# Two attention stages on one core: by-query products dealt out by a model of bank times, values taken one key block at a time, and GpSimd's clearing placed around its addition

## The chip, the cores and the metric

The kernel runs on one core of a Trainium2 chip. The metric is the device time of one execution in microseconds. Before the change it is 3426.84 us, the median of three runs (3424.1 to 3428.99). The result is a whole two-layer model; the change touches only its two attention stages.

## The reference, cut to what matters

Two cross-attention blocks follow each other. B = 4, S = 1024 positions, D = 512, H = 16 heads of 32.

```python
def _L0(q, k, ...):                     # causal
    Q, K, V = q @ Wq.T + bq, k @ Wk.T + bk, k @ Wv.T + bv     # split into 16 heads
    scores = einsum('bhqd,bhkd->bhqk', Q_, K_) / D_HEAD ** 0.5
    scores = where(causal, scores, -1e9)
    att = einsum('bhqk,bhkd->bhqd', softmax(scores, -1), V_)
    att_h = layer_norm(att + q, ln_g, ln_b)
    return gelu(att_h @ W1.T + b1) @ W2.T + b2 + att_h
def _L1(query, key, value, ...):        # rotary, mask given (here nothing is masked)
    q, k = rope((query @ q_w + q_b)), rope((key @ k_w))
    attn = softmax(where(mask, -inf, einsum('bhnc,bhmc->bhnm', q, k) * SCALE), -1)
    return einsum('bhnm,bhmd->bhnd', attn, v) @ proj_w + proj_b + query
```

## The kernel before, in words

The program runs in stages: projections, the causal attention (`attend`, tag att0), the feed-forward part, a projection, the second attention (`attend`, tag att1, not causal), and the output projection. `attend` is one function with two shapes.

Heads are taken in quads of four (HQ = 4), so there are NQ = 16 quads. A quad's 1024 queries are two halves of 512. The scores are computed twice. First **by query** (`by_query`, L850): 128 queries against up to 512 keys into one of three PSUM banks `s_bank`; VectorE reduces the bank to a row maximum (L799). When all units of a half are reduced, TensorE transposes the maxima (a "turn"), VectorE negates them (L793), and SyncE copies them by DMA into a further row of `qs` (`put_maxima`, L632). Then **by key** (`by_key`, L871): 128 keys against up to 512 queries, with that further row, into one of three banks `t_bank`; ScalarE takes the exponential into `probs` (L768). A step g is one key block of one half, with four such products, one per head. In att1 a quad has 16 steps of 512 columns. In att0 it has 12, with 512, 384, 256, 128 columns (first half) and 512 five times, 384, 256, 128 (second half), and the by-query units have 128 to 512 columns.

The values follow: `values(g)` (L889) multiplies the four blocks of `probs` of step g with the values, each head in its own 32 columns of the array, into `acc`. GpSimd adds the `probs` of each pair of steps (L723), and `totals(pair)` (L901) multiplies that sum with ones into `total`, for the softmax sums. In att0 GpSimd also clears the part of `probs` that lies above the diagonal (`clear`, L709), for the steps g0 to g3 and g8 to g11 of a quad, before `values` reads it; where a by-query unit crosses the diagonal, TensorE adds the mask by a product with the 128x128 tile `above` (`mask_query`, L830).

TensorE runs one order written out by hand. One **loop** of it handles the eight by-key products of the next pair of steps, in groups of two: `scores((u, u + 1))` interleaves the by-query units that `ahead` lists for these two with the two by-key products, and adds the masks at the end of the group. A unit that crosses the diagonal, and a plain one behind it in its group, is announced to VectorE (`s_ready`) only then; a group that contains a turn is run unit by unit with the two by-key products last. Behind the eight come `values(2p)`, `values(2p + 1)` and `totals(p - 1)`. `ahead` is filled by columns alone: a unit is due when the columns done by query fall under a lead over those done by key. A product waits until its bank of three is read out (`s_free`, `exps`).

GpSimd's loop is `clear(g + 2)`, `clear(g + 3)`, then the addition of pair p, which waits for `values(2p + 1)` (`used`). ScalarE copies `acc` and `total` out at each end of a half. SyncE's queue loads the next quads and stores the maxima.

Of the kernel before, what the change touches and what calls it, by code (L numbers as in the profile page):

```python
# [17 lines left out]
P = 128  # L18
# [6 lines left out]
NCH = S // CH  # L25
HQ = 4
# [432 lines left out]
SBANKS, TBANKS = 3, 3  # L459
PROBS = 6  # L460
TURN_AFTER = 4
MARGIN = 8 * CH


def attend(nc, tag, q, k, v, att, sums, mask=None, scan=None):

    causal = mask is None
# [39 lines left out]
    first, done = 0, 0  # L507
    while done < size[0] + MARGIN:
        done += weight[first]
        first += 1  # L510
    ahead, at, cols = [], first, 0
    for u in range(HQ * N):
        cols += steps[u // HQ % NP][3]
        ramp = size[0] + MARGIN + (LEAD - MARGIN) * cols / size[0]
        mine = []
        while at < len(order) and done < min(cols + LEAD, ramp):
            mine.append(at)
            done += weight[at]
            at += 1
        ahead.append(mine)  # L520
    assert at == len(order)
    for half in range(HALVES):
        u = HQ * (half // NCH * NP + first_of_half[half % NCH])
        assert turn_at[half] < first + sum(map(len, ahead[:u + 1]))

    with ExitStack() as ctx:
# [56 lines left out]
        def half_of(g):  # L583
            return g // NP * NCH + steps[g % NP][0]

# [9 lines left out]

        def crosses(i):
            if not causal or order[i][1] == "turn":
                return False
            half, h, t, c, k0, w = order[i]
            return k0 <= (half % NCH * HT + t) * P < k0 + w  # L600
# [80 lines left out]
        def _(pool):  # L681
# [33 lines left out]
            for pair in range(N // 2):  # L715
                g = 2 * pair
                for x in (g + 2, g + 3):
                    if x < N:
                        clear(x)
# [3 lines left out]
                nc.gpsimd.tensor_tensor(to, to, probs[:, (g + 1) % PROBS, :, 0:w2], ALU.add).then_inc(added, 1)  # L723
                b, x = divmod(pair, QUADS * NP // 2)
# [100 lines left out]
        def _(pe):  # L825
# [31 lines left out]
            def mask_query(i, ready=1):  # L857
                half, h, t, c, k0, w = order[i]
                row = half % NCH * HT + t
                add_mask(s_bank[:, i % SBANKS, row * P - k0:(row + 1) * P - k0], identb[:, :], above[:, :]  # L860
                         ).then_inc(s_ready, ready)
# [43 lines left out]
            def scores(us, masked):  # L905
                units = [i for u in us for i in ahead[u]]
                if any(order[i][1] == "turn" for i in units) or len(units) > SBANKS:
                    groups = [([i], []) for i in units] + [([], us)]
                else:
                    groups = [(units, us)]  # L910
                for units, us in groups:
                    marked = [i for i in units if crosses(i)]
                    plain = [i for i in units if marked and i > marked[0] and not crosses(i)]
                    for x in range(max(len(units), len(us))):
                        for i in units[x:x + 1]:
                            by_query(i, masked, held=i in marked + plain)
                        for u in us[x:x + 1]:
                            by_key(u // HQ, u % HQ, masked)
                    for i in marked:
                        mask_query(i, 1 + len(plain) if i == marked[-1] else 1)  # L920

            def program(masked):
                for i in range(first):
                    by_query(i, masked, held=crosses(i))
                    if crosses(i):
                        mask_query(i)
                pe.wait_ge(row_ready, 1)
                for u in range(0, 2 * HQ, 2):
                    scores((u, u + 1), masked)
# [467 lines left out]
```

## Time and profile before

| what | value |
|---|---|
| median of three runs | 3426.84 us |
| the profiled execution, its own time | 3428.42 us |
| its span, first to last instruction | 3426.8 us |
| mean granted TensorE clock | 0.935 |
| TensorE (PE) busy | 3017.3 us, 88% |
| VectorE (DVE) busy | 1901.6 us, 55% |
| GpSimd (POOL) busy | 1561.3 us, 46% |
| ScalarE (ACT) busy | 1331.6 us, 39% |

Times in rows are microseconds, those in groups of instructions nanoseconds where marked. A row of the timeline has the start, the duration, the engine, the line, the operation, the tiles written and read, the shape and a count; the bracket at its end is the idle time before it and what ended that. Matmul durations overlap: the time that a product takes is read from the distance between the starts of neighbours. A row of the windows has the stretch, its length, the busy time and count of each engine, the granted TensorE clock as a share of full speed, and the share of the DMA engines. L12 is line 12 of the kernel.

### The profile page before, as it was taken

The page shows a single profiled execution, that of the slowest core. Times are in us where ns is not written, and L with a number is a line of the kernel's source. Part 1 is how long each engine was busy: PE and PEld are TensorE (multiplying, and loading weights), DVE is VectorE, ACT ScalarE, POOL GpSimd, SP SyncE. Part 2 cuts the span into 40 slices and gives each one's busy share as a digit, 9 for nine tenths or more (in the row PEclk, how much of TensorE's full clock was granted, in tenths as well). Part 3 has the DMA queues.
Part 4 walks back from the last instruction along what each step waited for, and adds up shares of the span by engine and source line. Part 5 has one row for each costly group of instructions (what it writes and reads, how often), then busy time and mean ns, then how long its engine had stood idle before and what let it go on. Part 6 is the DMA issues. An engine that isn't in the chain of part 4 may idle for free. (4 is left out here: it accounts for less than half of the span.)

```text
span 3426.8 us, 43494 instructions
## 1 busy us (share of the span) xinstructions
PE 3017.3 (88%) x15712; PEld 1957.8 (57%) x15712; DVE 1901.6 (55%) x3013; ACT 1331.6 (39%) x2357; POOL 1561.3 (46%) x704
## 2 busy tenths in 40 slices
PE   4999988999999953999999996748999999999957
PEld 3888865454455423888878785634444444444436
DVE  6565646555555526434434442866666666666523
ACT  1222213555555531222222222223666666666611
POOL 3223232554455542211222223536776876866655
PEclk8999997999999976999999998877999999999979
DMA  6565654444434223111111112546242424232059
GB/s 203 178 219 176 230 157 103 107 112 112 106 100 100 63 72 104 50 44 37 43 49 44 50 44 86 169 162 151 54 96 66 96 53 107 55 92 55 20 168 294
DMA packets 237151, 362.17 MB, mean 106 GB/s; under 512 B 19762, under 2 KB 127795, under 8 KB 236979
## 3 DMA queue, kind: packets, MB, share of 16 engines
q1 hardware_dynamic: 207346, 273.76, 29.0%
q0 software_dynamic: 19904, 68.73, 6.5%
q10 hardware_dynamic: 9728, 17.31, 1.4%
q8 instruction: 118, 1.93, 0.2%
q14 instruction: 55, 0.44, 0.0%
HBM read 240.71 MB, written 118.49 MB: 105 GB/s over the span
## 5 line engine op out<-in xcount | busy, mean ns | idle before, releaser
L768 ACT ACTIVATE att_probs<-att_t_bank 128x512 f32<-128x512 f32 (+3 forms) x1792 | 868.5, 558 | 608.2 <-PE att_t_bank L871 597.2
L723 POOL TENSOR_TENSOR att_probs<-att_probs 128x2048 f32<-128x2048 f32 (+1 forms) x224 | 885.3, 3953 | 458.5 <-PE att_acc L889 457.4
L850 PE MATMUL att_s_bank<-att_ks,att_qs 96*128 96x512 f32 (+3 forms) x1792 | 781.6, 448 | 116.0 <-DMA att_ks<-scratch_k1l 42.4
L799 DVE TENSOR_REDUCE att_row_max<-att_s_bank 128x1 f32<-128x512 f32 (+3 forms) x1024 | 635.1, 632 | 432.5 <-PE att_s_bank L850 314.4
L871 PE MATMUL att_t_bank<-att_qs,att_ks 97*128 97x512 f32 (+3 forms) x1792 | 660.1, 391 | 12.1 <-DMA att_qs<-att_neg_max 7.3
L850 PEld LDWEIGHTS att_s_bank<-att_ks,att_qs 96*128 96x128 f32 x1792 | 353.1, 197 | 501.3 <-issue 189.3
L799 DVE TENSOR_REDUCE att_unit_max<-att_s_bank 128x1 f32<-128x512 f32 (+3 forms) x768 | 471.7, 614 | 161.8 <-PE att_s_bank L830 157.3
L889 PE MATMUL att_acc<-att_probs,att_vs 128*32 128x512 f32 (+3 forms) x3584 | 402.3, 569 | 0.0
L871 PEld LDWEIGHTS att_t_bank<-att_qs,att_ks 97*128 97x128 f32 x1792 | 342.3, 194 | 81.0 <-ACT att_probs L768 38.3
L1247 DVE CAST ffn_g_hi<-ffn_gelu 128x512 fp32r<-128x512 f32 x128 | 85.3, 666 | 356.0 <-ACT ffn_gelu L1160 355.6
L1160 ACT ACTIVATE ffn_gelu<-ffn_hid,ffn_b 128x512 f32<-128x512 f32 x128 | 88.2, 689 | 420.3 <-PE ffn_hid L1280 420.2
L901 PE MATMUL att_total<-att_probs,att_ones 128*32 128x512 f32 (+1 forms) x1792 | 231.2, 589 | 8.4 <-POOL att_probs L723 8.4
L1280 PE MATMUL ffn_acc<-ffn_g_hi,ffn_w_hi 128*128 128x512 f32 x512 | 201.7, 394 | 28.5 <-DVE ffn_g_lo L1249 28.5
L264 POOL TENSOR_TENSOR proj_s_lo<-proj_raw,proj_s_hi 128x2048 fp32r<-128x2048 f32 x18 | 84.4, 4708 | 278.7 <-ACT proj_s_hi L315 278.7
L1280 PE MATMUL ffn_hid<-ffn_y_hi,ffn_w_hi 128*128 128x512 f32 x512 | 201.1, 393 | 11.1 <-POOL ffn_y_lo L1108 9.2
L889 PEld LDWEIGHTS att_acc<-att_probs,att_vs 128*32 128x32 f32 x3584 | 96.4, 112 | 187.9 <-issue 130.6
L1280 PE MATMUL ffn_hid<-ffn_y_hi,ffn_w_lo 128*128 128x512 f32 x512 | 200.5, 392 | 0.0
L1280 PE MATMUL ffn_acc<-ffn_g_lo,ffn_w_hi 128*128 128x512 f32 x512 | 200.3, 391 | 0.0
L1280 PE MATMUL ffn_acc<-ffn_g_hi,ffn_w_lo 128*128 128x512 f32 x512 | 200.2, 391 | 0.0
L1280 PE MATMUL ffn_hid<-ffn_y_lo,ffn_w_hi 128*128 128x512 f32 x512 | 200.0, 391 | 0.0
L443 PE MATMUL proj_bank<-proj_s_hi,proj_w_hi 128*128 128x512 f32 x384 | 152.0, 396 | 38.7 <-POOL proj_s_lo L264 25.8
L709 POOL TENSOR_SCALAR_AFFINE_SELECT att_probs<-att_probs 128x512 f32<-128x512 f32 x128 | 80.7, 637 | 169.5 <-ACT att_probs L768 169.5
(142 smaller groups left out, 4128.3 us busy)
## 6 DMA issues: line engine op xcount, KB each, us to landing
scratch_v<-proj_full SPq DMA_DIRECT2D x64, 256.0 KB
att_qs<-scratch_q0h SPq DMA_DIRECT2D x64, 256.0 KB, 6.6
att_ks<-scratch_k0h SPq DMA_DIRECT2D x32, 512.0 KB, 8.8
att_vs<-scratch_v SPq DMA_DIRECT2D x32, 512.0 KB, 4.7
scratch_att<-att_att_sb ACTq DMA_DIRECT2D x64, 256.0 KB, 3.4
att_qs<-scratch_q1h SPq DMA_DIRECT2D x64, 256.0 KB, 8.0
att_ks<-scratch_k1h SPq DMA_DIRECT2D x32, 512.0 KB, 10.1
q_raw<-scratch_x POOLq DMA_DIRECT2D x10, 1024.0 KB, 9.6
```

What stands on the lines that cost most here:

```text
L264: nc.gpsimd.tensor_tensor(s_lo[s][:, x % NCH, :, :], raw[s][:, x % COPIES, :, :], s_hi[s][:, x % NCH, :, :].bitcast(FP32), ALU.subtract).t ...
L443: last = nc.tensor.matmul(bank[:, g % NB, :], left, right, start=(n == 0), stop=(n == 3 * KT - 1))
L723: nc.gpsimd.tensor_tensor(to, to, probs[:, (g + 1) % PROBS, :, 0:w2], ALU.add).then_inc(added, 1)
L768: nc.scalar.activation(probs[:, g % PROBS, h, 0:w], t_bank[:, u % TBANKS, 0:w], ACT.Exp, scale=SCALE).then_inc(exps, 1)
L799: nc.vector.tensor_reduce(to[:, half % 2, h * HT + t:h * HT + t + 1], s_bank[:, i % SBANKS, 0:w], AX.X, ALU.max).then_inc(s_free, 1)
L850: last = nc.tensor.matmul(to[:, 0:w], qs[0:ROWS, n % RING, hf, h, t * P:(t + 1) * P], ks[0:ROWS, n % RING, h, k0:k0 + w], start=True, stop ...
L871: last = nc.tensor.matmul(to[:, 0:w], ks[0:ROWS + 1, n % RING, h, j * P:(j + 1) * P], qs[0:ROWS + 1, n % RING, hf, h, q0 - hf * CH:q0 - hf ...
L889: last = nc.tensor.matmul(acc[DH * h:DH * (h + 1), at:at + w], vs[:, n % 2, j, h * DH:(h + 1) * DH], probs[:, g % PROBS, h, 0:w], start=j ...
L901: last = nc.tensor.matmul(total[DH * h:DH * (h + 1), at:at + w], ones[:, :], probs[:, g % PROBS, h, 0:w], start=j == 0, stop=True, skip_gr ...
L1160: nc.scalar.activation(gelu[:, f % 2, :], hid[:, f % 2, :], ACT.Gelu, bias=b1[:, f:f + 1]).then_inc(gelu_ready[f % 2], 1)
L1247: nc.vector.tensor_copy(g_hi[:, s, :], gelu[:, s, :]).then_inc(g_hi_ready, 1)
L1280: last = nc.tensor.matmul(to, l, r, start=first and n == 0, stop=last_one and n == count - 1)
```

## The change

In `attend` alone, for both stages:

- `deal()` replaces the filling of `ahead`. It walks through TensorE's order with assumed durations of products, masks, drains and switches, and gives a by-key product at most two by-query units, as long as the lead is not full and the bank of the next unit is free within 100 ns by its count; units up to the turn that is due soon are forced. In att1 the list stays one unit per by-key product; only at a turn it changes from "turn, unit" to "turn" and two units at the next product. In att0 units move by a few products: three 128-column ones from the loop of the steps g0, g1 to that of g2, g3, and one or two inside the loops of g4 to g9. No unit is added or dropped.
- `scores(u)` works on one by-key product: its units first, each mask right behind its unit (or behind two that both cross), each unit announced by itself; then the by-key product.
- `values(2p)` runs behind the fifth by-key product of the loop and `values(2p + 1)` behind the eighth. `totals(p - 1)` stays behind `values(2p + 1)`.
- GpSimd's loop becomes `clear(g + 2)`, the addition of pair p, `clear(g + 3)`.

```diff
--- before.py
+++ after.py
@@ -458,8 +458,11 @@
 RING = 3
 SBANKS, TBANKS = 3, 3
 PROBS = 6
+VALUES_AFTER = (4, 7)
 TURN_AFTER = 4
 MARGIN = 8 * CH
+LATENCY, MASK, CHANGE = 300, 90, 350
+MOST, CALM = 2, 100
 
 
 def attend(nc, tag, q, k, v, att, sums, mask=None, scan=None):
@@ -504,24 +507,71 @@
 
     size = [sum(x[5] for x in units_of(hf)) for hf in range(NCH)]
     LEAD = max(size) + MARGIN
-    first, done = 0, 0
-    while done < size[0] + MARGIN:
-        done += weight[first]
-        first += 1
-    ahead, at, cols = [], first, 0
-    for u in range(HQ * N):
-        cols += steps[u // HQ % NP][3]
-        ramp = size[0] + MARGIN + (LEAD - MARGIN) * cols / size[0]
-        mine = []
-        while at < len(order) and done < min(cols + LEAD, ramp):
-            mine.append(at)
-            done += weight[at]
+    def crosses(i):
+        if not causal or order[i][1] == "turn":
+            return False
+        half, h, t, c, k0, w = order[i]
+        return k0 <= (half % NCH * HT + t) * P < k0 + w
+
+    def half_of(g):
+        return g // NP * NCH + steps[g % NP][0]
+
+    def product(w):
+        return max(65, 20 + w * 107 // 256)
+
+    def spread(w):
+        return w * 421 // 256
+
+    def drained(w):
+        return 90 + w
+
+    def deal():
+        now = vector = scalar = 0
+        s_empty, t_empty = [0] * len(order), []
+        before = []
+        at, lead = 0, 0
+
+        def unit(i):
+            nonlocal now, vector
+            w = weight[i] or P
+            now = max(now, s_empty[i - SBANKS] if i >= SBANKS else 0) + product(w) + (MASK if crosses(i) else 0)
+            vector = max(vector, now + LATENCY) + drained(w)
+            s_empty[i] = vector + 50
+
+        def patient(i, most):
+            return i < len(order) and max(s_empty[i - SBANKS], now) - now <= most
+
+        while lead < size[0] + MARGIN:
+            unit(at)
+            lead += weight[at]
             at += 1
-        ahead.append(mine)
-    assert at == len(order)
-    for half in range(HALVES):
-        u = HQ * (half // NCH * NP + first_of_half[half % NCH])
-        assert turn_at[half] < first + sum(map(len, ahead[:u + 1]))
+        first = at
+        for pair in range(-1, N // 2):
+            for x in range(2 * HQ):
+                u = 2 * HQ * (pair + 1) + x
+                if u < HQ * N:
+                    w = steps[u // HQ % NP][3]
+                    lead -= w
+                    due = turn_at[half_of(min(u // HQ + 1, N - 1))]
+                    mine = []
+                    while at < len(order) and (at <= due or lead < LEAD and len(mine) < MOST and patient(at, CALM)):
+                        unit(at)
+                        lead += weight[at]
+                        mine.append(at)
+                        at += 1
+                    before.append(mine)
+                    now = max(now, t_empty[u - TBANKS] if u >= TBANKS else 0) + product(w)
+                    scalar = max(scalar, now + LATENCY) + drained(w)
+                    t_empty.append(scalar + 50)
+                if pair >= 0 and x in VALUES_AFTER:
+                    now += CHANGE + spread(steps[(2 * pair + VALUES_AFTER.index(x)) % NP][3])
+            if pair >= 1:
+                now += spread(steps[2 * (pair - 1) % NP][3])
+        before[-1] += range(at, len(order))
+        return first, before
+
+    first, ahead = deal()
+    assert first + sum(map(len, ahead)) == len(order)
 
     with ExitStack() as ctx:
         m = Places(nc, ctx, tag)
@@ -580,9 +630,6 @@
         sum_stored = m.sems("sum_stored", 2)
         block = m.block()
 
-        def half_of(g):
-            return g // NP * NCH + steps[g % NP][0]
-
         def ends_half(g):
             return g % NP in last_of_half
 
@@ -592,12 +639,6 @@
 
         def diagonals(g):
             return sum(diagonal(x) for x in range(NP)) * (g // NP) + sum(diagonal(x) for x in range(g % NP + 1))
-
-        def crosses(i):
-            if not causal or order[i][1] == "turn":
-                return False
-            half, h, t, c, k0, w = order[i]
-            return k0 <= (half % NCH * HT + t) * P < k0 + w
 
         def starts_half(g):
             return g % NP in first_of_half
@@ -714,13 +755,14 @@
             clear(1)
             for pair in range(N // 2):
                 g = 2 * pair
-                for x in (g + 2, g + 3):
-                    if x < N:
-                        clear(x)
+                if g + 2 < N:
+                    clear(g + 2)
                 w, w2 = steps[g % NP][3], steps[(g + 1) % NP][3]
                 pool.wait_ge(used, g + 2)
                 to = probs[:, g % PROBS, :, w - w2:w]
                 nc.gpsimd.tensor_tensor(to, to, probs[:, (g + 1) % PROBS, :, 0:w2], ALU.add).then_inc(added, 1)
+                if g + 3 < N:
+                    clear(g + 3)
                 b, x = divmod(pair, QUADS * NP // 2)
                 if not causal and b + 1 < B and x % 2 == 1 and 0 <= x - 9 < 2 * KB:
                     addends(b + 1, (x - 9) // 2)
@@ -854,11 +896,11 @@
                 if not held:
                     last.then_inc(s_ready, 1)
 
-            def mask_query(i, ready=1):
+            def mask_query(i):
                 half, h, t, c, k0, w = order[i]
                 row = half % NCH * HT + t
                 add_mask(s_bank[:, i % SBANKS, row * P - k0:(row + 1) * P - k0], identb[:, :], above[:, :]
-                         ).then_inc(s_ready, ready)
+                         ).then_inc(s_ready, 1)
 
             def by_key(g, h, masked):
                 n, (hf, j, q0, w) = g // NP, steps[g % NP]
@@ -902,36 +944,33 @@
                                             start=j == 0, stop=True, skip_group_check=True)
                 last.then_inc(summed, 1)
 
-            def scores(us, masked):
-                units = [i for u in us for i in ahead[u]]
-                if any(order[i][1] == "turn" for i in units) or len(units) > SBANKS:
-                    groups = [([i], []) for i in units] + [([], us)]
-                else:
-                    groups = [(units, us)]
-                for units, us in groups:
-                    marked = [i for i in units if crosses(i)]
-                    plain = [i for i in units if marked and i > marked[0] and not crosses(i)]
-                    for x in range(max(len(units), len(us))):
-                        for i in units[x:x + 1]:
-                            by_query(i, masked, held=i in marked + plain)
-                        for u in us[x:x + 1]:
-                            by_key(u // HQ, u % HQ, masked)
-                    for i in marked:
-                        mask_query(i, 1 + len(plain) if i == marked[-1] else 1)
+            def units(which, masked):
+                which = list(which)
+                while which:
+                    two = which[:2] if crosses(which[0]) and crosses(which[1 if which[1:] else 0]) else which[:1]
+                    for i in two:
+                        by_query(i, masked, held=crosses(i))
+                    for i in two:
+                        if crosses(i):
+                            mask_query(i)
+                    which = which[len(two):]
+
+            def scores(u, masked):
+                units(ahead[u], masked)
+                by_key(u // HQ, u % HQ, masked)
 
             def program(masked):
-                for i in range(first):
-                    by_query(i, masked, held=crosses(i))
-                    if crosses(i):
-                        mask_query(i)
+                units(range(first), masked)
                 pe.wait_ge(row_ready, 1)
-                for u in range(0, 2 * HQ, 2):
-                    scores((u, u + 1), masked)
+                for u in range(2 * HQ):
+                    scores(u, masked)
                 for pair in range(N // 2):
-                    for u in range(2 * HQ * (pair + 1), min(2 * HQ * (pair + 2), HQ * N), 2):
-                        scores((u, u + 1), masked)
-                    values(2 * pair)
-                    values(2 * pair + 1)
+                    for x in range(2 * HQ):
+                        u = 2 * HQ * (pair + 1) + x
+                        if u < HQ * N:
+                            scores(u, masked)
+                        if x in VALUES_AFTER:
+                            values(2 * pair + VALUES_AFTER.index(x))
                     if pair:
                         totals(pair - 1)
                 totals(N // 2 - 1)
```

## Rows read from the trace of the kernel before

**Rows 1.** Windows (length; PE, PEld, DVE, ACT, POOL busy; clock; DMA): att0, att1.
```profile
533.00:1254.00 721.00, 663.79 (x4326) 352.62 (x4326) 386.84 (x791) 370.26 (x832) 376.48 (x224) 0.94 0.37 91
2360.00:3210.00 850.00, 840.44 (x4746) 400.31 (x4745) 587.53 (x1007) 530.33 (x1006) 606.66 (x143) 1.00 0.31 75
```
**Rows 2.** Windows of one quad each: three of att0, then one of att1.
```profile
768.40:813.42 45.02, 41.28 (x275) 22.12 (x275) 25.71 (x52) 23.27 (x52) 23.53 (x15) 0.96 0.43 106
991.66:1035.60 43.94, 41.14 (x275) 21.89 (x275) 24.58 (x51) 23.19 (x52) 23.57 (x15) 0.96 0.39 97
1035.60:1077.86 42.26, 39.44 (x275) 21.31 (x275) 24.59 (x51) 23.21 (x52) 23.53 (x15) 1.00 0.41 101
2524.30:2581.90 57.60, 56.95 (x323) 27.13 (x322) 39.73 (x68) 35.91 (x68) 39.47 (x10) 1.00 0.32 74
```
**Rows 3.** Timeline of TensorE's products in one loop of att1.
```profile
2703.82 0.50 PE L850 MATMUL att_s_bank<-att_ks,att_qs 96*128 96x512 f32 x1
2704.16 0.40 PE L871 MATMUL att_t_bank<-att_qs,att_ks 97*128 97x512 f32 x1
2704.39 0.40 PE L850 MATMUL att_s_bank<-att_ks,att_qs 96*128 96x512 f32 x1
...
2707.84 0.40 PE L871 MATMUL att_t_bank<-att_qs,att_ks 97*128 97x512 f32 x1
2708.17 1.92 PE L889 MATMUL att_acc<-att_probs,att_vs 128*32 128x512 f32 x16
2709.91 1.04 PE L901 MATMUL att_total<-att_probs,att_ones 128*32 128x512 f32 x8
2710.88 0.50 PE L850 MATMUL att_s_bank<-att_ks,att_qs 96*128 96x512 f32 x1
```
**Rows 4.** Timeline of VectorE and ScalarE in the same loop.
```profile
2704.36 0.69 DVE L799 TENSOR_REDUCE att_row_max<-att_s_bank 128x1 f32<-128x512 f32 x1 [2.17 <-PE att_s_bank L850]
...
2704.65 4.22 ACT L768 ACTIVATE att_probs<-att_t_bank 128x512 f32<-128x512 f32 x8 [0.95 <-PE att_t_bank L871]
...
2704.96 0.68 DVE L799 TENSOR_REDUCE att_unit_max<-att_s_bank 128x1 f32<-128x512 f32 x1
```
**Rows 5.** Timeline of TensorE in att0, the loop of g0 and g1.
```profile
722.13 0.39 PE L850 MATMUL att_s_bank<-att_ks,att_qs 96*128 96x256 f32 x1
...
723.91 0.50 PE L850 MATMUL att_s_bank<-att_ks,att_qs 96*128 96x512 f32 x1 [0.46 <-DVE att_unit_max L799]
...
725.10 0.29 PE L830 MATMUL att_s_bank<-att_above,att_identb 128*128 128x128 bf16 x2
725.19 0.48 PE L850 MATMUL att_s_bank<-att_ks,att_qs 96*128 96x512 f32 x1
725.51 0.34 PE L871 MATMUL att_t_bank<-att_qs,att_ks 97*128 97x384 f32 x1
...
729.81 0.47 PE L850 MATMUL att_s_bank<-att_ks,att_qs 96*128 96x128 f32 x1 [0.92 <-DVE att_row_max L799]
...
734.25 0.69 PE L850 MATMUL att_s_bank<-att_ks,att_qs 96*128 96x384 f32 x1
```
**Rows 6.** Timeline of VectorE in the same loop.
```profile
724.83 0.70 DVE L804 TENSOR_TENSOR att_row_max<-att_row_max,att_unit_max 128x16 f32<-128x16 f32 x1
...
728.37 1.20 DVE L785 TENSOR_REDUCE att_most_masked<-att_piece 128x1 f32<-128x1024 uint32 x1
729.49 0.66 DVE L799 TENSOR_REDUCE att_row_max<-att_s_bank 128x1 f32<-128x128 f32 x3
```
**Rows 7.** Waits of VectorE from 620 to 1200 us (total, times, longest).
```profile
DVE att_unit_max L799 <- PE att_s_bank L830: 132.6, 66, 3.5
```
**Rows 8.** Timeline of GpSimd around an addition of g6 and g7.
```profile
716.31 4.56 POOL L723 TENSOR_TENSOR att_probs<-att_probs 128x2048 f32<-128x2048 f32 x1 [0.53 <-PE att_acc L889]
720.83 1.22 POOL L709 TENSOR_SCALAR_AFFINE_SELECT att_probs<-att_probs 128x512 f32<-128x512 f32 x2
```
**Rows 9.** The tile of the maxima: issue to landing of its 64 DMAs.
```profile
DMA to landing us min/median/max: 1.8/1.8/12.2
```

## Prediction

> **What bounds the kernel now.** I read the windows of the stages first. The two attention stages take about 721 and 957 us of the span; in both TensorE is busy over 90% of the time, VectorE and ScalarE little over half [rows 1]. So TensorE's own order sets the end, and only its idle time and its clock can be won. Then one quad of each stage: att0 takes 45.02 us where VectorE also scans the mask and the clock dips once, 43.94 with a dip and no scan, 42.26 with neither (clock 1.00); att1 takes 57.60 us, all at clock 1.00 [rows 2]. Then single products, because busy time overlaps and hides the waits: the distances between starts in one loop of att1 [rows 3], the readers of the banks beside them [rows 4], and the worst loop of att0 [rows 5, 6].
>
> **The prices.** In att1 a 512-column product takes 0.23 us (2704.16 to 2704.39), which is 0.213 for 512 columns at 2.4 GHz and 0.02 more; I price narrower ones the same way (estimates: 0.18, 0.12, 0.065 us for 384, 256, 128 columns). Four groups of four value products take 1.74 us, 0.435 a group, two groups to a 512-column `values` (0.87) and two to a `totals`. A switch to the values and back costs 0.10 at the entry (0.33 instead of 0.23), 0.10 at the exit (0.97 for the two last groups instead of 0.87) and 0.11 at the second product behind it (0.34): 0.31 us [rows 3]. So a loop of att1 is 16 x 0.233 + 6 x 0.435 + 0.31 = 6.65 us of work in a period of 7.06: it waits 0.41 us for banks. VectorE takes a bank every 0.60 us, ScalarE eight in 4.22 us, and VectorE begins 0.54 us after the product's start [rows 4]. A mask costs 0.13 (0.04 itself, and the product behind it 0.32 instead of 0.23) [rows 5].
>
> **att1.** Nothing is added but the second switch. Three banks hold 1.8 us of VectorE's work. In the new loop the first five pairs take 2.4 us from empty banks; the fourth by-query product wants its bank at 1.51 and gets it at 0.54 + 0.74 = 1.28, the fifth at 1.97 against 1.88. Then `values(2p)` takes 0.87 + 0.31, in which VectorE catches up, and the last three pairs find all banks free. The wait of 0.41 goes, a switch of 0.31 comes: 6.65 + 0.31 = 6.96 us, 0.10 less a loop. The turn: a quad is 8 x 7.06 + 1.12, so each of its two turns costs 0.56 now. With "turn, by-key, values, two units" it should cost its own 0.1. The negated maxima are then ready before 3.3 us of the loop, their DMA lands 1.8 us after its issue as a rule [rows 9], and the first product that needs them comes at 7.3: covered, with 2 us to spare; the loads ahead of it in SyncE's queue keep their order. A quad: 8 x 6.96 + 0.2 = 55.9 against 57.6, 1.7 less; 14 quads 24 us. The last quad has no by-query work, and its loops are bound by ScalarE and the values in turn; interleaving gives about 0.4 in each of seven, 3 us. The first I take at nothing. att1: -27 us.
>
> **att0, work.** Of a quad, by columns: 96 products 17.1, 32 masks 4.2, two turns 0.2, values and totals (4608 and 2560 columns at 0.87 per 512) 12.2, together 33.7 us. Six switches make it 35.6, and the clean quad of 42.26 [rows 2] has 6.7 us of waits. Where they are: a group announces its crossing units only at its end, and VectorE waits for that mask 132.6 us on one of its tiles alone between 620 and 1200 us [rows 7]; then TensorE waits for VectorE (0.46 at 723.91). The loop of g0 and g1 is the worst: 722.13 to 734.25, 12.1 us for 6 of work [rows 5]. Its group with the turn runs unit by unit into VectorE's 0.70 combining step and 1.20 us scan [rows 6], TensorE is idle 0.92 before 729.81, and from about there the clock is at half.
>
> **att0, after.** I walked the new order loop by loop with these prices, a bank coming free 0.14 us after its reduction (0.60, 0.47, 0.34, 0.20 us for the four widths; the 128-column one from three in 0.66 [rows 6]). Work and switches, then waits: g0,g1 6.2 + 0.3; g2,g3 5.1 + 0.1; g4,g5 6.5 + 0.2; g6,g7 7.1 + 0.3; g8,g9 7.4 + 0.1; g10,g11 4.7 + 0.1. The units are announced as they come, three of four small ones after the turn have left the bad loop, and the scan lies beside `values` and `totals`, at 0.3 us instead of 1.1. That is 38.1 with 12 switches (6 x 0.31 = 1.9 of them new).
>
> **GpSimd's clearing.** One place gets a new wait. Now both blocks are cleared ahead of the addition; after it, `clear(g9)` stands behind the addition of g6 and g7, which cannot start before `values(g7)` and takes 4.56 us [rows 8]. It starts about 0.7 us before the loop of g10 and g11 begins, ends at 3.85, and the clearing (0.61) at 4.5. TensorE wants `values(g9)` at 2.9: a wait of 1.7 us, of which 0.4 would be there anyway, since `totals` of the same pair stands right behind. Queued behind it are that `totals` and the whole next loop. The other additions ahead of a clearing (g10/g11 short, g0/g1 and g8/g9 3.5 us) end before `values` comes. In att1 nothing is cleared. So a clean quad is 38.1 + 1.7 = 39.8, and 0.15 for the scan in half of them: 40.
>
> **The clock.** A dip costs 43.94 - 42.26 = 1.7 us a quad [rows 2], and nearly every quad of att0 has one, behind the loop that goes. The new wait of 1.7 us could cause one in its place; I take half, 0.8: 40.8. Against 44.3 (eight quads like the first row, six between the other two) this is 3.5 less, 49 us over 14 quads. The last quad gives 3, the first, half of it at the low clock, nothing. att0: -52 us.
> The trace shows clock 1.00 through 850 us of att1 although TensorE waits 0.41 us in every loop, and 0.96 in an att0 quad with longer waits [rows 1, 2]. The Trainium skill ("TensorE: Matmul & The Clock Gate", section "A second HAM failure mode: psum-queue depth-cycling") says that waits from cycling through PSUM banks make the clock swing. The trace agrees for att0 and not for att1; by that rule alone the change would lift both, by the rows only att0.
>
> **The sum.** 3428.4 (the profiled execution's own time; its span is 1.6 less) - 27 - 52 = 3349. It stood 1.6 us above the median of the runs, so the predicted median is 3348.
>
> **The rivals.**
> (a) The clearing keeps the clock down. The idle stretch before `values(g9)` is the only one over 1 us that I leave in a quad, and one of 0.9 among smaller ones stood before today's dips. Then every quad dips (0.8 more, 11 us), and if att1's bank waits come back in two portions, a loop loses the 0.31 of the switch instead of gaining 0.10: 128 x 0.41 = 52 us more at the worst, of which I take two fifths, 21: 3348 + 11 + 21 = 3380. For it: the fifth by-query product has 0.1 us of room. Against: the other banks are free by count.
> (b) The clock no longer dips, and the addition overlaps better than I count: 0.8 a quad and up to 1 of the 1.7: 3348 - 11 - 14 = 3323. For it: the loop that causes the dips goes from 12.1 to 6.5 us.
> (c) Slower: the switch. 224 switches are added (128 and 96), 70 us of my sum at 0.31; no row shows a values group entered and left within one loop with all banks behind it. At a price over 0.31 + 79/224 = 0.66 us the kernel is slower than before; at 0.75, 3348 + 224 x 0.44 = 3447. For it: `values(2p)` ends a stream that runs without a gap. Against: 0.31 is the same at every entry and exit I looked at, and even at half clock it would hardly double.
> (d) Nothing: the new order is held by ScalarE's banks where I count only VectorE's, the gain of the turns pays for the switches: 3427. ScalarE's 4.22 us a loop speaks against it.
>
> **How the numbers follow.** Forecast (3332 to 3368) 0.55, (a) 0.18, (b) 0.17, (c) 0.05, (d) 0.05. The range goes from (b)'s end without any dip or clearing wait, 3305, to (a) with half of att1's gain lost, 3400; beyond it lie (c), (d) and tails, under 2 in 10. About 0.2% (7 us) is what a measurement can tell from no change: faster 0.91, same 0.03, slower 0.06.
>
> **What the profile would show.** Right: att1 loops of 6.96 us and quads near 55.9, two entries of `values` a loop with 0.33 before each; att0's loop of g0,g1 at 6.5; VectorE's waits for L830's successor mostly gone; a wait of `values(g9)` for the clearing near 1.7 us, once a quad. Wrong: a wait for a bank in the first five pairs of att1, ScalarE as releaser of by-key products, a clock dip in att1, or the first products behind `values(2p)` later than 0.11 over their price.

## The result and the profile after

The changed kernel takes 3348.0 us, the median of four runs (3342.35 to 3353.22); the kernel before took 3427.9 beside it. The ratio is 0.9766, with a 95% interval of 0.9746 to 0.9786. The prediction was 3348. That the number fits is partly luck: its terms were off in both directions and cancelled, as the parts below show.

The profiled execution took 3353.2 us, with a span of 3351.6. Windows of the changed kernel (length, busy time of PE, PEld, DVE, ACT, POOL, granted clock, DMA share, GB/s): all of att0, all of att1, two quads of att0, one of att1.

```profile
533.00:1193.00 660.00, 629.19 (x4339) 324.23 (x4339) 397.71 (x800) 369.57 (x832) 374.30 (x224) 0.96 0.41 100
2269.00:3206.00 937.00, 923.14 (x5152) 439.32 (x5152) 647.59 (x1088) 569.44 (x1088) 675.33 (x160) 0.98 0.31 75
...
873.70:913.40 39.70, 38.38 (x276) 19.86 (x274) 26.13 (x53) 23.10 (x52) 23.40 (x15) 1.00 0.44 107
913.40:953.11 39.71, 38.38 (x275) 19.87 (x274) 25.00 (x52) 23.11 (x52) 23.41 (x15) 1.00 0.44 108
...
2467.00:2523.40 56.40, 56.40 (x324) 27.09 (x323) 40.46 (x69) 35.56 (x70) 39.72 (x10) 1.00 0.33 76
```

Beside [rows 1, 2]: att0 is 61 us shorter; att1, 937 us where it took 957, is 20 shorter. A quad of att0 takes 39.7 us, with the scan (the first of the two) and without, where the three of [rows 2] took 42.26 to 45.02; its clock is 1.00 in each. A quad of att1 takes 56.4 instead of 57.60.

TensorE in one loop of att1, where [rows 3] show the loop before, cut to its switches:

```profile
2634.87 0.50 PE L892 MATMUL att_s_bank<-att_ks,att_qs 96*128 96x512 f32 x1
2635.20 0.39 PE L913 MATMUL att_t_bank<-att_qs,att_ks 97*128 97x512 f32 x1
...
2637.08 0.40 PE L913 MATMUL att_t_bank<-att_qs,att_ks 97*128 97x512 f32 x1
2637.41 1.06 PE L931 MATMUL att_acc<-att_probs,att_vs 128*32 128x512 f32 x8
2638.41 0.50 PE L892 MATMUL att_s_bank<-att_ks,att_qs 96*128 96x512 f32 x1
2638.75 0.39 PE L913 MATMUL att_t_bank<-att_qs,att_ks 97*128 97x512 f32 x1
...
2639.68 0.40 PE L913 MATMUL att_t_bank<-att_qs,att_ks 97*128 97x512 f32 x1
2640.01 1.07 PE L931 MATMUL att_acc<-att_probs,att_vs 128*32 128x512 f32 x8
2640.89 1.04 PE L943 MATMUL att_total<-att_probs,att_ones 128*32 128x512 f32 x8
2641.87 0.50 PE L892 MATMUL att_s_bank<-att_ks,att_qs 96*128 96x512 f32 x1
```

The loop takes 7.00 us (2634.87 to 2641.87). The values are entered twice, 0.33 us behind the last by-key product; two groups last 1.00 to the next product, 0.13 more than 0.87; and the product behind that comes 0.34 later. Each switch costs the third of a microsecond that the trace before had at its one switch. The list of TensorE's idle stretches has none that VectorE ended between 610 and 1150 us, and none at all in the middle of att1. One wait in att0 is too well hidden for that list: the product behind the turn starts 0.34 us after it (718.60 and 718.94), and 0.02 after it in i_one_input below.

GpSimd and TensorE around `values(g9)`, where the clearing now stands behind the addition; these are two answers of the timeline, one for each engine:

```profile
707.42 4.55 POOL L763 TENSOR_TENSOR att_probs<-att_probs 128x2048 f32<-128x2048 f32 x1 [1.97 <-PE att_acc L931]
711.93 1.22 POOL L750 TENSOR_SCALAR_AFFINE_SELECT att_probs<-att_probs 128x512 f32<-128x512 f32 x2
...
710.86 0.55 PE L913 MATMUL att_t_bank<-att_qs,att_ks 97*128 97x128 f32 x3
712.61 0.85 PE L931 MATMUL att_acc<-att_probs,att_vs 128*32 128x384 f32 x8 [1.20 <-POOL att_probs L750]
```

The addition ends at about 711.95, the clearing of g9 at 712.5, and only then do the values start, 1.5 us after the start of the last by-key product; 1.20 us of that is idle. The waits of TensorE from 610 to 1150 us show it once in each of 14 quads, and nothing else:

```profile
PE att_acc L931 <- POOL att_probs L750: 16.8, 14, 1.2
```

### The profile page after: what moved, and what is told of

It is laid out like the page before. It is cut to its first block and busy times, and to the rows that moved or that the text cites. A ratio compares the mean times of both kernels' runs of the same rounds, so it can differ in the third digit from the quotient of the medians.

```text
span 3351.6 us, 43494 instructions
## 1 busy us (share of the span) xinstructions
PE 2966.3 (89%) x15712; PEld 1924.1 (57%) x15712; DVE 1918.4 (57%) x3013; ACT 1326.4 (40%) x2357; POOL 1558.2 (46%) x704
## 5 line engine op out<-in xcount | busy, mean ns | idle before, releaser
L892 PE MATMUL att_s_bank<-att_ks,att_qs 96*128 96x512 f32 (+3 forms) x1792 | 727.8, 428 | 64.8 <-DMA att_ks<-scratch_k1l 42.8
L913 PE MATMUL att_t_bank<-att_qs,att_ks 97*128 97x512 f32 (+3 forms) x1792 | 674.3, 397 | 13.3 <-DMA att_qs<-att_neg_max 10.4
L892 PEld LDWEIGHTS att_s_bank<-att_ks,att_qs 96*128 96x128 f32 x1792 | 344.2, 197 | 485.6 <-DVE att_unit_max L841 156.0
L931 PE MATMUL att_acc<-att_probs,att_vs 128*32 128x512 f32 (+3 forms) x3584 | 439.1, 562 | 22.5 <-POOL att_probs L750 22.4
L943 PE MATMUL att_total<-att_probs,att_ones 128*32 128x512 f32 (+1 forms) x1792 | 223.0, 570 | 5.5 <-POOL att_probs L763 5.5
L931 PEld LDWEIGHTS att_acc<-att_probs,att_vs 128*32 128x32 f32 x3584 | 71.0, 108 | 154.8 <-ACT att_probs L810 82.8
L1147 POOL TENSOR_TENSOR ffn_y_lo<-ffn_h,ffn_y_hi 128x1024 fp32r<-128x1024 f32 x18 | 44.1, 2449 | 242.0 <-ACT ffn_y_hi L1183 242.0
```

What stands on the lines that cost most here:

```text
L892: last = nc.tensor.matmul(to[:, 0:w], qs[0:ROWS, n % RING, hf, h, t * P:(t + 1) * P], ks[0:ROWS, n % RING, h, k0:k0 + w], start=True, stop ...
L913: last = nc.tensor.matmul(to[:, 0:w], ks[0:ROWS + 1, n % RING, h, j * P:(j + 1) * P], qs[0:ROWS + 1, n % RING, hf, h, q0 - hf * CH:q0 - hf ...
L931: last = nc.tensor.matmul(acc[DH * h:DH * (h + 1), at:at + w], vs[:, n % 2, j, h * DH:(h + 1) * DH], probs[:, g % PROBS, h, 0:w], start=j ...
L943: last = nc.tensor.matmul(total[DH * h:DH * (h + 1), at:at + w], ones[:, :], probs[:, g % PROBS, h, 0:w], start=j == 0, stop=True, skip_gr ...
```

## The experiments

All were timed beside the kernel before. "Quad" is the mean distance of the first by-key products of successive quads, the first and last quad left out; all from the profiled execution.

| kernel | median us | ratio (95%) | first quad of att0 | quad att0 | quad att1 |
|---|---|---|---|---|---|
| before | 3428 to 3432 | 1 | 51.6 | 44.5 | 57.6 |
| changed | 3348.0 | 0.977 (0.975 to 0.979) | 60.1 | 39.7 | 56.4 |
| a_announce | 3413.6 | 0.996 (0.994 to 0.997) | 51.6 | 43.7 | 57.1 |
| b_split | 3411.7 | 0.996 (0.994 to 0.997) | 50.2 | 44.3 | 57.2 |
| c_clears_first | 3355.4 | 0.978 (0.976 to 0.981) | 58.0 | 41.0 | 56.4 |
| d_together | 3367.9 | 0.982 (0.980 to 0.984) | 55.3 | 40.2 | 57.1 |
| e_three_entries | 3439.3 | 1.003 (1.002 to 1.004) | 63.3 | 40.2 | 62.0 |
| f_start_together | 3360.5 | 0.980 (0.977 to 0.983) | 54.0 | 40.9 | 56.4 |
| g_g9_first | 3360.2 | 0.980 (0.977 to 0.983) | 58.9 | 40.8 | 56.4 |
| h_one_input_g9 | 3325.9 | 0.969 (0.967 to 0.972) | 59.1 | 38.5 | 56.4 |
| i_one_input | 3339.7 | 0.974 (0.972 to 0.976) | 60.2 | 39.4 | 56.4 |
| j_one_input_start | 3321.9 | 0.969 (0.967 to 0.971) | 54.1 | 38.5 | 56.4 |
| k_before_one_input | 3423.9 | 0.999 (0.997 to 1.000) | 51.5 | 44.3 | 57.6 |
| l_old_lists | 3376.2 | 0.984 (0.981 to 0.988) | 53.3 | 41.4 | 57.2 |

**Each part undone.** First the split:

```diff
-                        if x in VALUES_AFTER:
-                            values(2 * pair + VALUES_AFTER.index(x))
+                        if x == 2 * HQ - 1:
+                            values(2 * pair)
+                            values(2 * pair + 1)
```

> The changed kernel with both values products behind the eighth by-key product; its dealing is left as it is. Theory: the wait of 0.41 a loop comes back in att1 and the switch of 0.31 goes: loops 7.05 to 7.1 instead of 7.00, quads 57.2 instead of 56.4; att0 quads 1 us longer than 39.7; but the low clock at the start of att0 ends at about 559 us as before instead of 575, 8 us back. In all 3348 + 12 + 14 - 8 = 3366. Rival (the split is worth nothing): 3340, by the start alone.

It took 3367.9 us. One quad of each stage of d_together:

```profile
791.76:831.92 40.16, 38.20 (x276) 20.84 (x275) 25.86 (x53) 23.37 (x52) 23.36 (x15) 1.00 0.49 120
...
2469.40:2526.50 57.10, 56.91 (x323) 27.12 (x322) 39.73 (x68) 35.91 (x68) 39.55 (x10) 1.00 0.32 75
```

The split is worth 20 us: 0.7 us a quad in att1 (its loop goes back to 7.05 us, its turn loop from 7.21 to 7.39), 0.5 in att0, and 5.6 in att0's last quad and 2.4 in att1's, where only keys and values are left. I had expected 1 a quad in att0. The first quad is 4.8 us shorter with the values together, of the 8.5 that it grew.

Then the dealing:

```diff
-    first, ahead = deal()
+    first, ahead = columns_alone()      # the loop of the kernel before
```

> The changed kernel with its dealing undone alone: the by-query units are listed by columns, as in the kernel before; order, split and GpSimd's clearing are the changed ones. In b_split, which also had the old clearing, the combining was held 2.3 us and the loop of g0 and g1 took 10.97. Theory: with the new clearing it is held about 1 us, that loop takes about 9.5, a quad 42.5 with a clock dip in most: 3390 us; dealing is worth 40 us. Rival (b_split was slow by the held combining alone and dealing is worth little): a loop near 7.5, 3360 or less.

It took 3376.2 us. Two quads of att0 (with and without the scan) and one of att1:

```profile
754.98:796.37 41.39, 39.18 (x276) 20.05 (x274) 26.25 (x53) 23.21 (x52) 23.39 (x15) 1.00 0.47 116
920.57:960.94 40.37, 39.03 (x275) 20.02 (x274) 25.14 (x52) 23.21 (x52) 23.40 (x15) 1.00 0.44 106
...
2469.40:2526.60 57.20, 56.74 (x322) 27.14 (x322) 40.46 (x70) 35.64 (x69) 42.21 (x11) 1.00 0.32 75
```

Dealing is worth 28 us: 1.7 a quad in att0, mostly in the loop of g0 and g1 (8.3 us against 6.4), and 0.8 a quad in att1, all at the turns (7.6 us against 7.21), less 7 in the first quad. The loop lay between theory and rival, and the clock dipped in 2 of the 14 quads only, against the theory. So with the clearing placed around the addition the dips hardly hang on the dealing; with both clearings first they do, as shown further down.

The rest of the change, one step after the other from before: a_announce is the new order of units, masks and by-key products with the old lists, the values together and both clearings first; b_split adds the split.

```diff
-                for x in (g + 2, g + 3):        # c_clears_first, and a, b: these lines
-                    if x < N:                   # stand ahead of the addition again
-                        clear(x)
```

> The changed TensorE order alone without its dealing and without the split: each by-query unit is masked and announced by itself, units first, then the by-key product; the units are listed by columns as in the kernel before, both values products stay behind the eighth by-key product, GpSimd clears both blocks ahead of its addition. My theory: the held announcements and the group with the turn were most of att0's waits, and the clock dips came from them. Then an att0 quad falls from 45.0 to about 41 without dips, att1's loop stays at 7.05 with its turn loop somewhat under 7.64: in all about 3370 us. Rival (the split is what lets VectorE catch up, announcing earlier only moves its waits): att0 quads stay over 43.5 with dips, 3410 or more.

> As a_announce, with values(2p) behind the fifth by-key product. Theory: att1's loop goes from 7.05 to 7.00 (a bank wait of 0.41 for a switch), about 7 to 10 us, att0 1 us a quad more: some 25 us under a_announce. Rival: the added switches cost what the waits gave, no difference in att1, and the low clock at the start of att0 lasts until 575 us again instead of 559.

Both missed: 3413.6 and 3411.7. The quads of att0 kept a clock dip each, 6.8 us long in most of a_announce and up to 13.7 in b_split, which alternates between 42.3 and 46.5 us. The loop of g0 and g1 took 11.8 and 11.0 us (medians of the 14 quads), where it took 11.6 before. In att1 the theory held for the loop (7.06, then 7.00), but the turn cost more with the split and the old lists, 7.6.

**GpSimd's order.**

> The changed kernel with GpSimd's old order, both clearings ahead of the addition. Theory: the wait of values(g9) for its clearing (1.5 us between the third by-key product and the values in the loop of g10 and g11) shrinks to the 0.4 of the totals, an att0 quad goes from 39.7 to about 38.6, 16 us in all: 3332 us. Rival: the clearing of g9 ahead of the addition delays the addition itself, since it waits for g9's exponentials, and the totals wait instead: within 4 us of the changed kernel.

> The changed kernel where only clear(g9) is put ahead of the addition of g6 and g7; the other clearings stay where the change has them. Theory: the same 1.1 us a quad as with all clearings first, 3332 us. Rival: within 4 us of 3348.

```diff
+                early = causal and g % NP == 6
                 if g + 2 < N:
                     clear(g + 2)
+                if early:
+                    clear(g + 3)
...
-                if g + 3 < N:
+                if g + 3 < N and not early:
```

The target was hit and the sum was not: 3355.4 and 3360.2. The loop of g10 and g11 fell from 6.48 to 5.54 us, as expected. But the next loop, of g0 and g1, rose from 6.43 to 7.8 and more, and clock dips came back in about every second quad (8 and 6 of 14). In att0 alone, where no other stage adds its scatter, c_clears_first and g_g9_first are 16 and 15 us longer than the changed kernel. GpSimd, VectorE and TensorE in that loop of g_g9_first, from three answers of the timeline:

```profile
712.15 3.48 POOL L766 TENSOR_TENSOR att_probs<-att_probs 128x1536 f32<-128x1536 f32 x1
715.59 1.21 POOL L750 TENSOR_SCALAR_AFFINE_SELECT att_probs<-att_probs 128x512 f32<-128x512 f32 x2
...
714.51 2.32 DVE L849 TENSOR_TENSOR att_row_max<-att_row_max,att_unit_max 128x16 f32<-128x16 f32 x1
716.75 2.47 DVE L844 TENSOR_REDUCE att_row_max<-att_s_bank 128x1 f32<-128x512 f32 x4
...
717.49 0.50 PE L895 MATMUL att_s_bank<-att_ks,att_qs 96*128 96x512 f32 x1 [1.08 <-DVE att_row_max L844]
```

VectorE's combining of the two row maxima, 128 by 16 numbers, took 2.32 us: it began beside GpSimd's addition and ended at 716.83, just after GpSimd's two clearings (716.80). All banks were then full and TensorE stood 1.08 us. The same instruction takes 0.17 us in att1. The tile of the maxima in the changed kernel and in g_g9_first (min, median, max in ns):

```profile
L846 DVE TENSOR_TENSOR att_row_max<-att_row_max,att_unit_max x48: 174/176/957, 551.9 to 3162.7; 128x16 f32<-128x16 f32 x48
```
```profile
L849 DVE TENSOR_TENSOR att_row_max<-att_row_max,att_unit_max x48: 174/176/2316, 550.3 to 3170.9; 128x16 f32<-128x16 f32 x48
```

The 0.70 in [rows 6] was the same thing: the addition beside it ended as the combining did. The Trainium skill ("SBUF — State Buffer", section "Who interferes with whom") says that a VectorE instruction with two SBUF inputs contends with a GpSimd instruction that reads SBUF, that the one that comes second is blocked, and that a reduction never is. The trace agrees in that the combining came second, 2.36 us after the addition began, and took 2.32 instead of 0.17. The test is to give the combining one input:

```diff
-        nc.vector.tensor_tensor(row_max[:, half % 2, :], row_max[:, half % 2, :], unit_max[:, half % 2, :], ALU.max)
+        nc.vector.tensor_reduce(row_max[:, half % 2, :], both[:, half % 2, :, :], AX.X, ALU.max)
```

> The changed kernel; VectorE's combining of the two row maxima, a product of two tiles in SBUF (0.17 us in att1, 0.96 in att0 where GpSimd's addition runs beside it, 2.32 where addition and two clearings follow each other), is written as one reduction over one tile that holds both. Theory: an instruction of VectorE with two inputs in SBUF is held until GpSimd is idle, one with a single input isn't: it takes under 0.25 us in att0 too, the wait of 0.2 us before a product in the loop of g0 and g1 goes, an att0 quad goes from 39.7 to 39.4 and the kernel loses some 5 us: about 3343. Rival (it is the semaphore or the drain ahead of it that takes the time): still 0.9 us, 3348.

> As i_one_input, with clear(g9) ahead of the addition of g6 and g7 (as in g_g9_first). Theory: the combining no longer waits for GpSimd, so the stall of 1.1 us in the loop of g0 and g1 goes that ate the gain of g_g9_first; that loop takes 6.3 us, g10/g11 5.54, a quad 38.6, no clock dips: 3348 - 16 = 3332. Rival (the stall came from the additions' times themselves): the loop stays at 7.8, quads at 40.1 with dips, 3358.

Both held, 3339.7 and 3325.9 us. All 48 combinings now take 0.19 us, and a quad of h_one_input_g9 38.5:

```profile
L850 DVE TENSOR_REDUCE att_row_max<-att_both x48: 185/186/188, 552.2 to 3132.0; 128x16 f32<-128x32 f32 x48
```
```profile
748.81:787.31 38.50, 38.30 (x276) 19.77 (x275) 25.44 (x53) 23.21 (x52) 23.41 (x15) 1.00 0.51 125
```

The dips are gone, and the early clearing, which by itself cost 7 to 12 us, now gains 14 (in att0 alone it cost 15 and gains 15). In the kernel before the same edit changes little:

> The kernel before with the combining as one reduction over one tile (0.70 us there, of which about 0.5 is held by GpSimd). Theory: the stalls of its g0/g1 loop come from the group with the turn and the held announcements; 0.5 us a quad at most, 3428 - 8 = 3420. Rival: the held combining is what tips the clock, its dips go with it, and it falls by over 25 us.

It took 3423.9 us, 0.999 with an interval that touches 1. So the rival falls: the old g0/g1 loop is as slow without the held combining (11.5 us). That the group with the turn and the held announcements make it slow is not shown apart. The kernel before also has both clearings first and yet its combining took 0.70: it began 2.8 us into the addition and ended with it. In a_announce and b_split, which have both clearings first too, it began 1.8 us in and was held 2.3 us, to the end of the clearing behind the addition. b_split and l_old_lists differ in GpSimd's order alone, and that is 36 us (3411.7 and 3376.2): the combining is held 2.32 us in the one and 0.96 in the other, and the dips of every quad are nearly all gone in the second.

The runs allow the same comparison the other way. All four kernels here have the new announcing and the split:

| median us (quads of att0 with a dip, of 14) | both clearings first | addition between them |
|---|---|---|
| old lists | 3411.7 (14), b_split | 3376.2 (2), l_old_lists |
| dealt lists | 3355.4 (8), c_clears_first | 3348.0 (0), changed |

Dealing is worth 56 us where the combining is held 2.32 us and 28 where it is held 0.96; the new clearing is worth 36 with the old lists and 7 with the dealt ones. The two edits mend in large part the same loop, that of g0 and g1 (11.0, 8.3, 9.3 and 6.4 us), so their gains don't add up.

**The price of a switch.**

```diff
-                        if x in VALUES_AFTER:
-                            values(2 * pair + VALUES_AFTER.index(x))
+                        if x in (2, 5):
+                            values(2 * pair + (2, 5).index(x))
```

> The changed kernel with values(2p) behind the third by-key product, values(2p + 1) behind the sixth and the totals behind the eighth: one switch more in every loop, 224 in all. Theory (a switch costs 0.31 and no bank wait is left to win): att1 loops go from 7.00 to 7.3, att0 quads from 39.7 to 41.6, 3348 + 70 = 3418 us. Rival (a switch is cheaper where the banks still had waits): under 3390.

It took 3439.3 us, more than expected. Windows of one loop of att1, of by-key products and their exponentials alone, in e_three_entries without and with the end of a half, then in the changed kernel:

```profile
2616.20:2623.53 7.33, 3.16 (x8) 1.52 (x8) 4.24 (x8) 1.00 0.06 22
...
2630.88:2639.76 8.88, 3.15 (x8) 1.52 (x8) 4.34 (x8) 1.00 0.19 57
```
```profile
2585.78:2592.78 7.00, 3.16 (x8) 1.52 (x8) 4.13 (x8) 1.00 0.11 40
```

The plain loop confirms 0.33 us for a switch. The surplus is in the two loops of a quad with a half's end and the turn, 1.6 us longer than the others. It is the held combining again, this time in att1. GpSimd, VectorE and TensorE in that loop, from three answers of the timeline:

```profile
2628.58 4.58 POOL L763 TENSOR_TENSOR att_probs<-att_probs 128x2048 f32<-128x2048 f32 x1 [2.75 <-PE att_acc L931]
...
2630.26 2.94 DVE L846 TENSOR_TENSOR att_row_max<-att_row_max,att_unit_max 128x16 f32<-128x16 f32 x1
...
2633.85 0.50 PE L892 MATMUL att_s_bank<-att_ks,att_qs 96*128 96x512 f32 x1 [0.64 <-DVE att_row_max L841]
```

With the values entered earlier the addition starts earlier, and the combining falls into it: it takes 2.94 us (median of att1 2.93, against 0.17 in the changed kernel) and ends with the addition, and TensorE then waits for a bank (last row). That wait is 0.64 of the 1.6 us; the turn accounts for 0.2 as in the changed kernel, and the rest, which I put down to the full banks behind it, is not taken apart. The first values of the half don't wait for ScalarE's copy of `acc`: they start 0.32 us behind the last by-key product, as everywhere. In att0 the third entry cost 0.5 us a quad, not 1.9, since there the combining was held less (0.44 us) and the wait for the clearing shrank: the loop of g10 and g11 took 6.09 instead of 6.48. No run has three entries with the one-input combining, so what the third entry costs by itself is shown by the plain loop alone.

**The start of att0.**

> As g_g9_first, and in the first three pairs of each attention stage both values products stay together behind the eighth by-key product. Theory: the clock of att0 rises when the first long run of values products comes, so at about 559 us of the span instead of 575, and the first quad takes 52 us instead of 60: 8 us less than g_g9_first, 3324. Rival (the rise depends on the dealing or comes by chance of the moment): the low clock lasts until about 575 and the time is that of g_g9_first.

> As h_one_input_g9, and in the first three pairs of att0 alone both values products stay together. Theory: the low clock at the start of att0 ends at about 557 us as in f_start_together instead of 573, the first quad takes 54 instead of 59 us: 5 us less than h_one_input_g9, 3327. Rival: no difference to h_one_input_g9.

```diff
+                        if causal and pair < 3:
+                            if x == 2 * HQ - 1:
+                                values(2 * pair)
+                                values(2 * pair + 1)
-                        if x in VALUES_AFTER:
+                        elif x in VALUES_AFTER:
```

Windows from 562 to 575 us, h_one_input_g9 first, then j_one_input_start, then l_old_lists:

```profile
562.00:575.00 13.00, 13.00 (x53) 6.44 (x52) 6.47 (x14) 5.38 (x9) 3.92 (x3) 0.50 1.05 229
```
```profile
562.00:575.00 13.00, 12.54 (x89) 6.57 (x88) 9.61 (x21) 8.74 (x16) 3.02 (x4) 1.00 1.00 230
```
```profile
562.00:575.00 13.00, 13.00 (x84) 6.96 (x84) 9.65 (x19) 8.24 (x16) 5.76 (x3) 1.00 0.38 96
```

With the first values of two steps in one run the clock is at 2.4 GHz from about 560 us on; with the split it is at 1.2 GHz until 575, with 53 products in the stretch instead of 89. The first quad took 54 instead of 59 us, in f as in j. The totals move by less than they can show: 3360.5 against 3360.2, and 3321.9 against 3325.9.

The long run of values is not the whole cause, though. b_split and l_old_lists split the values as well, with the old lists, and there the clock rose 45 and 50 us after att0's first product, against 63 in the changed kernel and 50 in j_one_input_start. (b_split's expectation had named the late rise as its rival; it did not come.) Only the split and the dealt lists together leave the clock low until 575 us, and either one undone brings the rise forward by 12 us or more. f's rival, that the rise depends on the dealing, is thus half right. What in the two together holds the clock down stays open; that the first quad changes with them is shown, a gain in the median isn't.

j_one_input_start is the best of all, 3321.9 us, 0.9686 (0.9667 to 0.9706): 26 us under the changed kernel by the medians.

## Why the prediction was right, and where it was wrong

The terms of the sum, in us, from the two profiled executions:

| term | predicted | measured |
|---|---|---|
| att0, 14 quads | -49 | -67 (44.5 to 39.7 each) |
| att0, first quad | 0 | +8.5 (51.6 to 60.1) |
| att0, opening and last quad | -3 | -3.5 |
| att1, 14 quads | -24 | -17 (57.6 to 56.4 each) |
| att1, opening, first and last quad | -3 | -3.6 |
| stages that the change leaves alone | 0 | +7 |
| sum | -79 | -75 |

The profiled execution of the changed kernel is the longest of its four, 5 us over their median; by the medians the move is 79 to 80 us.

- *The walk through att0* was right: 40 for a clean quad, 39.7 measured. By loop (without the scan's share): 6.5, 5.2, 6.7, 7.4, 7.5, 6.5 predicted, 6.4, 5.3, 7.0, 7.2, 7.3, 6.5 measured. Its work and switches add up to 37.0, while the prices in the same text give 37.4; so it was exact to half a microsecond at best.
- *The wait for the clearing* was right in place and somewhat large: 1.7 at one point once a quad (the times given there make it 1.6), 1.20 us idle measured. What I charged to it, 1.3 over the old order, was 0.94 in its loop and wrong for the kernel, since the old order costs more in the next loop.
- *The combining step* was a price copied from a row, 0.70, without asking why a 16-element operation takes it. It took 0.96 here, and 2.32 in the other order. The prediction missed this mechanism.
- *The clock*: I let half of the dips stay; none did (+0.8 a quad, 11 us). Rival (a), that the idle stretch before `values(g9)` would bring them back, falls: 1.20 us of idle there cause none. The 1.08 in g_g9_first did go with dips, in the loop where they stood before.
- *The first quad* I took at nothing. The low clock lasted 16 us longer. This is the other mechanism that the prediction lacked: with the values together the quad is 5 us shorter (d, f, j), with the old lists 7 (l), and why the two edits together hold the clock down is open.
- *att1's loop*: 6.96 predicted, 7.00 measured, since the exit of a switch costs 0.13 instead of 0.10. The turn costs 0.21 a loop instead of 0.1. Together 1.2 a quad instead of 1.7.
- *Rival (c)*, the dear switch: 0.33 us in e_three_entries' plain loop, as priced. What e_three_entries took over the 3418 expected stands in 28 loops of att1 with the held combining (1.35 us each over a plain loop and its turn, 38 in all), of which att0's cheaper entry gave 19 back. Rival (d) falls, as does (b)'s half about the clearing; its half about the dips was right.
- *The stages in between*: from att0's last product to att1's first it is 1073.8 us before and 1078.5 after, and 1062 to 1076 in the other kernels, whose code there is the same. That scatter is as large as several terms of the sum.

In short, the quads of att0 gave 18 us more than predicted, and against that stood +8.5 in att0's first quad, +7 in the quads of att1 and +7 in the stages that the change leaves alone.

## What to carry to other kernels

Undone one at a time, interleaving the values was worth 20 us and dealing units by when a bank is free 28. Such a number holds only beside the other edits: announcing and splitting together gave under 20 us while the combining was held 2.3 us, and dealing gave 56 there, three units of it leaving the loop with the stall; GpSimd's order was worth 36 us with the old lists and 7 with the dealt ones. When a tiny operation has a long time in the trace, compare it with the same operation elsewhere before it is used as a price: here 0.17, 0.70, 0.96 and 2.32 us for one instruction pointed to another engine. Rewriting that instruction gave 8 us in the changed kernel and 34 in g_g9_first. A better place for one instruction can be paid for one loop later; read the neighbouring loop before judging.

## What the runs showed of the hardware

- VectorE's operation with two inputs in SBUF was held through GpSimd's addition (0.96 us in the changed kernel, 2.94 in att1 of e_three_entries), and in g_g9_first through two clearings that followed it (714.51 to 716.83 us). In the changed kernel it came through at the end of the addition (717.10) although a clearing began at 717.01. What decides whether it slips in between is open.
- A reduction with one input in SBUF took 185 to 188 ns in all 48 places, beside GpSimd or not.
- With the dealt lists the granted clock rose 15 us earlier when the values products of two steps came in one run instead of two (560.0 and 574.9 us); with the old lists it rose as early in spite of the split (556.0 in l_old_lists). Dips went with the waits for banks in the g0/g1 loop, not with TensorE's longest single wait.
